# Expert rows in nine blocks per expert, three groups of three, in place of ten blocks in five items

**Profile.** How to read it: one execution, slowest core, us unless ns; L and a number is a source line. 1 busy time by engine, 2 the same in 40 slices (tenths; PEclk the granted TensorE clock), 3 DMA queues, 4 the chain that set the end, 5 groups by cost and what they waited for, 6 DMA issues and landing times. The chain is left out here.

```text
span 2929.4 us, 47015 instructions
## 1 busy us (share of the span) xinstructions
PE 2454.7 (84%) x15892; PEld 1790.5 (61%) x15892; DVE 1743.0 (60%) x4205; ACT 1330.3 (45%) x3308; POOL 837.2 (29%) x777
## 2 busy tenths in 40 slices
PE   5777699999995898798999999789678877747774
PEld 3555466666664777467899999656355555425553
DVE  6666688888885887430000000153589999957884
ACT  1222167777773455332222222123366666535763
POOL 1000056666663444520000000260121211114553
PEclk9999899999998999899999999899799999868996
DMA  3000000001003201611121212340100000010001
GB/s 75 1 0 0 28 31 30 32 29 32 29 22 130 85 32 49 181 48 33 61 67 61 66 60 66 83 119 19 31 19 18 17 20 14 6 35 19 19 15 51
DMA packets 134918, 126.86 MB, mean 43 GB/s; under 512 B 44416, under 2 KB 126151, under 8 KB 133880
## 3 DMA queue, kind: packets, MB, share of 16 engines
q1 hardware_dynamic: 120632, 103.99, 12.0%
q0 software_dynamic: 5760, 12.87, 1.5%
q10 hardware_dynamic: 8384, 8.24, 0.9%
HBM read 82.26 MB, written 40.95 MB: 42 GB/s over the span
## 5 line engine op out<-in xcount | busy, mean ns | idle before, releaser
L1824 DVE COPY ex_y<-ex_ps_y 112x512 f32<-112x512 f32 x40 | 27.6, 691 | 519.3 <-PE ex_ps_y L1791 519.3
L1791 PE MATMUL ex_ps_y<-moe_w,ex_hT 128*112 128x256 f32 x1280 | 282.9, 379 | 0.0
L1813 ACT ACTIVATE ex_hT<-ex_ps_h 128x448 f32<-128x448 f32 x160 | 86.9, 543 | 408.6 <-PE ex_ps_h L1781 408.6
L876 ACT ACTIVATE ca_es<-ca_scores,ca_nm 125x112 f32<-125x112 f32 x1024 | 257.4, 401 | 27.7 <-DVE ca_nm L735 27.5
L1781 PE MATMUL ex_ps_h<-ex_xT,moe_w 128*128 128x224 f32 x1280 | 251.6, 355 | 1.1 <-ACT ex_xT L1805 1.1
L1791 PEld LDWEIGHTS ex_ps_y<-moe_w,ex_hT 128*112 128x112 f32 x1280 | 223.4, 177 | 46.7
L1781 PEld LDWEIGHTS ex_ps_h<-ex_xT,moe_w 128*128 128x128 f32 x1280 | 244.4, 192 | 4.5 <-ACT ex_xT L1805 1.5
L1855 POOL DMA_INDIRECT co_rows<-expert_out,moe_batch_slots x64 | 63.7, 996 | 637.7 <-issue 637.7
L735 DVE TENSOR_REDUCE ca_nm<-ca_scores 125x8 f32<-125x896 f32 x192 | 198.8, 1075 | 44.2 <-PE ca_scores L824 44.1
L937 POOL TENSOR_TENSOR ca_folded<-ca_es 125x896 f32<-125x896 f32 x96 | 200.2, 2085 | 70.4 <-ACT ca_es L876 64.1
L824 PE MATMUL ca_scores<-ca_qm,ca_kT 64*125 64x448 f32 x768 | 179.7, 571 | 5.1 <-ACT ca_es L876 3.0
(11 more groups left out here) (469 smaller groups left out, 5834.5 us busy)
## 6 DMA issues: line engine op xcount, KB each, us to landing
moe_w<-L_ffn_moe_w SPq DMA_DIRECT2D x16, 1024.0 KB, 18.0
ca_ct<-ctx SPq DMA_DIRECT2D x32, 375.0 KB
expert_in<-ma_zeros SPq DMA_DIRECT2D x7, 1280.0 KB
ex_xr<-expert_in SPq DMA_DIRECT2D x40, 224.0 KB, 2.8
expert_out<-ex_y SPq DMA_DIRECT2D x40, 224.0 KB, 2.3
ck_ct<-ctx ACTq DMA_DIRECT2D x16, 375.0 KB
ck_ct<-ctx SPq DMA_DIRECT2D x16, 375.0 KB
lc_cx<-context_by_head SPq DMA_DIRECT2D x64, 64.0 KB
```

The costliest lines, as they stand in the source:

```text
L876: last = nc.scalar.activation(es[:, t, a * S:(a + 1) * S], ps_s[0:TN, 2 * i + h // 4, h % 4 * S:(h % 4 + 1) * S], ACT.Exp, bias=nm[:, t, a ...
L1791: last = nc.tensor.matmul(ps_y[p % 2][0:S, b * D:(b + 1) * D], hT[:, p % 2, f, b * S:(b + 1) * S], w2s[:, p // PER, f], start=f == 0, stop ...
L1813: nc.scalar.activation(hT[:, p % 2, 2 * h:2 * h + 2].rearrange("p f n -> p (f n)"), ps_h[h][:, 0:2 * R2], ACT.Gelu).then_inc(g_done[h], 1)
```

**Timings so far.**

| what | value |
|---|---|
| time, median of 3 | 2932.66 us (2920.24 to 2933.4) |
| time of the profiled execution | 2931.24 us |
| its span | 2929.4 us |
| mean granted TensorE clock | 0.931 |
| TensorE busy (matmul) | 2454.7 us, 84% |
| VectorE busy | 1743.0 us, 60% |
| ScalarE busy | 1330.3 us, 45% |
| the expert stage, by its TensorE instructions | about 1341 to 1880 us |

**Task.**

```python
cap = int(np.ceil(N * TOP_K / N_EXP * CAP_F))      # 3584 * 2 / 8 * 1.25 = 1120
...
exp_in = padded_tokens.reshape(N_EXP, cap, H)      # (8, 1120, 256)
act = jax.nn.gelu(jnp.einsum('ech,ehf->ecf', exp_in, moe_w1), approximate=False)
exp_out = jnp.einsum('ecf,efh->ech', act, moe_w2).reshape(N_EXP * cap, H)
```

**Patch.** Each expert's 1120 rows are cut into eight blocks of 128 and one of 96, and taken in three groups of three blocks (384, 384 and 352 rows), so that the stage has 24 groups in place of 40 items. A group is loaded and stored with two transfers, two blocks in the first and the last block in the second. Each of the eight hidden slices now has a PSUM bank of its own (three banks in turn), a GELU of its own and a signal of its own, where two slices shared them. Each block of the second layer has a PSUM bank, a copy to SBUF and a signal of its own, where the two blocks of an item shared them. The transposes of the two halves of the width go to two banks in place of one.

```diff
--- before.py
+++ after.py
@@ -1698,9 +1698,12 @@
 
 
 
-    R2 = 2 * S
-    PER = CAP // R2
+    BL = 3
+    R = BL * P
+    PER = -(-CAP // R)
+    LAST = CAP - (PER * BL - 1) * P
     FC = F // P
+    HB = 3
     UN = NE * PER
     with ExitStack() as own:
         sb = lambda n, s, d=FP32: own.enter_context(nc.sbuf_tensor("ex_" + n, s, d))
@@ -1708,20 +1711,18 @@
         sem = own.enter_context(semaphores(nc, "ex_"))
         two = lambda n: [sem(f"{n}{i}") for i in range(2)]
         aff = [sb(m, [P, DC]) for m in ("weight", "bias")]
-        xr = sb("xr", [S, 2, 2, D])
-        xT = sb("xT", [P, 2, DC, R2])
-        hT = sb("hT", [P, 2, FC, R2])
-        y = sb("y", [S, 2, 2, D])
-        ps_t = pb("t")
-        ps_h = [pb(f"h{i}") for i in range(4)]
-        ps_y = [pb(f"y{i}") for i in range(2)]
+        xr = sb("xr", [P, 2, BL, D])
+        xT = sb("xT", [P, 2, DC, R])
+        hT = sb("hT", [P, 2, FC, R])
+        y = sb("y", [P, 2, BL, D])
+        ps_t = [pb(f"t{i}") for i in range(DC)]
+        ps_h = [pb(f"h{i}") for i in range(HB)]
+        ps_y = [pb(f"y{i}") for i in range(BL)]
         affine, w_ready = sem("affine"), two("w_ready")
         x_ready, y_stored = two("x_ready"), two("y_stored")
-        t_done, xT_done, m2_done, y_done = sem("t_done"), sem("xT_done"), sem("m2_done"), sem("y_done")
-        h_done = [sem(f"h_done{i}") for i in range(4)]
-        g_done = [sem(f"g_done{i}") for i in range(4)]
+        t_done, xT_done, h_done, g_done, m2_done, y_done = (
+            sem(m) for m in ("t_done", "xT_done", "h_done", "g_done", "m2_done", "y_done"))
         U = 2 * PER
-        rows = lambda a: a[0:ROWS].rearrange("(u b s) n -> u s b n", b=2, s=S)
 
         def n(k, p):
             return U * k + p
@@ -1729,10 +1730,23 @@
         def turn(k, p):
             return PER * k + p // 2
 
-        def after(k, p, eng, s, back=1):
+        def after(k, p, eng, s, back=1, per=1):
 
             if not (isinstance(k, int) and n(k, p) < back):
-                eng.wait_ge(s, n(k, p) - back + 1)
+                eng.wait_ge(s, per * (n(k, p) - back + 1))
+
+        def rows_of(p, b):
+
+            return LAST if p % PER == PER - 1 and b == BL - 1 else P
+
+        def count(p):
+            return (BL - 1) * P + rows_of(p, BL - 1)
+
+        def at(a, k, p, b, blocks):
+
+            first = 2 * CAP * k + CAP * (p // PER) + R * (p % PER) + P * b
+            many = P if blocks > 1 else rows_of(p, b)
+            return a[bass.ds(first, blocks * many)].rearrange("(b s) n -> s b n", s=many)
 
         block = own.enter_context(nc.Block())
 
@@ -1744,53 +1758,57 @@
             def load(k, p):
                 if p % PER == 0 and later(k):
                     q = p // PER
-                    sp.wait_ge(m2_done, n(k, p) - PER)
+                    sp.wait_ge(m2_done, BL * (n(k, p) - PER))
                     sp.dma_start(w1s[:, q], w1[2 * k + q].rearrange("(c p) f -> p c f", p=P)).then_inc(w_ready[q], 16)
                     sp.dma_start(w2s[:, q], w2[2 * k + q].rearrange("(c p) n -> p c n", p=P)).then_inc(w_ready[q], 16)
                 after(k, p, sp, t_done, 2)
-                sp.dma_start(xr[:, p % 2], rows(xin)[n(k, p)]).then_inc(x_ready[p % 2], 16)
+                sp.dma_start(xr[:, p % 2, 0:BL - 1], at(xin, k, p, 0, BL - 1)).then_inc(x_ready[p % 2], 16)
+                sp.dma_start(xr[0:rows_of(p, BL - 1), p % 2, BL - 1:BL], at(xin, k, p, BL - 1, 1)).then_inc(x_ready[p % 2], 16)
 
             def store(k, p):
-                sp.wait_ge(y_done, n(k, p) + 1)
-                sp.dma_start(rows(yout)[n(k, p)], y[:, p % 2]).then_inc(y_stored[p % 2], 16)
+                sp.wait_ge(y_done, BL * n(k, p) + BL - 1)
+                sp.dma_start(at(yout, k, p, 0, BL - 1), y[:, p % 2, 0:BL - 1]).then_inc(y_stored[p % 2], 16)
+                sp.wait_ge(y_done, BL * n(k, p) + BL)
+                sp.dma_start(at(yout, k, p, BL - 1, 1), y[0:rows_of(p, BL - 1), p % 2, BL - 1:BL]).then_inc(y_stored[p % 2], 16)
 
             pipeline(sp, UN, [(store, 3), (load, 0)], U)
             for s in y_stored:
-                sp.wait_ge(s, 16 * (UN // 2))
+                sp.wait_ge(s, 32 * (UN // 2))
 
         @block.tensor
         def _(pe):
             def transposed(k, p):
-                pe.wait_ge(x_ready[p % 2], 16 * (turn(k, p) + 1))
+                pe.wait_ge(x_ready[p % 2], 32 * (turn(k, p) + 1))
                 after(k, p, pe, xT_done)
                 for i in range(DC):
-                    for b in range(2):
-                        last = nc.tensor.transpose(ps_t[:, i * R2 + b * S:i * R2 + (b + 1) * S],
-                                                   xr[:, p % 2, b, i * P:(i + 1) * P], c["ident"][0:S, 0:S])
+                    for b in range(BL):
+                        r = rows_of(p, b)
+                        last = nc.tensor.transpose(ps_t[i][:, b * P:b * P + r], xr[0:r, p % 2, b, i * P:(i + 1) * P], c["ident"][0:r, 0:r])
                 last.then_inc(t_done, 1)
 
             def up(k, p):
                 pe.wait_ge(xT_done, n(k, p) + 1)
                 if p % PER == 0 and later(k):
                     pe.wait_ge(w_ready[p // PER], 32 * k)
-                for h in range(4):
-                    after(k, p, pe, g_done[h])
-                    for j in range(2):
-                        f = 2 * h + j
-                        for i in range(DC):
-                            last = nc.tensor.matmul(ps_h[h][:, j * R2:(j + 1) * R2], w1s[:, p // PER, i, f * P:(f + 1) * P],
-                                                    xT[:, p % 2, i], start=i == 0, stop=i == DC - 1)
-                    last.then_inc(h_done[h], 1)
+                for f in range(FC):
+                    if not (isinstance(k, int) and FC * n(k, p) + f < HB):
+                        pe.wait_ge(g_done, FC * n(k, p) + f - HB + 1)
+                    for i in range(DC):
+                        last = nc.tensor.matmul(ps_h[(FC * p + f) % HB][:, 0:count(p)], w1s[:, p // PER, i, f * P:(f + 1) * P],
+                                                xT[:, p % 2, i, 0:count(p)], start=i == 0, stop=i == DC - 1)
+                    last.then_inc(h_done, 1)
 
             def down(k, p):
-                after(k, p, pe, y_done, 2)
-                for b in range(2):
+                for b in range(BL):
+                    r = rows_of(p, b)
+                    if not (isinstance(k, int) and n(k, p) < 1):
+                        pe.wait_ge(y_done, BL * (n(k, p) - 1) + b + 1)
                     for f in range(FC):
-                        if b == 0 and f % 2 == 0:
-                            pe.wait_ge(g_done[f // 2], n(k, p) + 1)
-                        last = nc.tensor.matmul(ps_y[p % 2][0:S, b * D:(b + 1) * D], hT[:, p % 2, f, b * S:(b + 1) * S],
+                        if b == 0:
+                            pe.wait_ge(g_done, FC * n(k, p) + f + 1)
+                        last = nc.tensor.matmul(ps_y[b][0:r, 0:D], hT[:, p % 2, f, b * P:b * P + r],
                                                 w2s[:, p // PER, f], start=f == 0, stop=f == FC - 1)
-                last.then_inc(m2_done, 1)
+                    last.then_inc(m2_done, 1)
 
             pipeline(pe, UN, [(transposed, 0), (down, 1), (up, 0)], U)
 
@@ -1800,28 +1818,29 @@
 
             def copy_t(k, p):
                 act.wait_ge(t_done, n(k, p) + 1)
-                after(k, p, act, h_done[3], 2)
+                after(k, p, act, h_done, 2, FC)
                 for i in range(DC):
-                    last = nc.scalar.activation(xT[:, p % 2, i], ps_t[:, i * R2:(i + 1) * R2], ACT.Identity,
+                    last = nc.scalar.activation(xT[:, p % 2, i, 0:count(p)], ps_t[i][:, 0:count(p)], ACT.Identity,
                                                 bias=aff[1][:, i:i + 1], scale=aff[0][:, i:i + 1])
                 last.then_inc(xT_done, 1)
 
             def gelus(k, p):
-                after(k, p, act, m2_done, 2)
-                for h in range(4):
-                    act.wait_ge(h_done[h], n(k, p) + 1)
-                    nc.scalar.activation(hT[:, p % 2, 2 * h:2 * h + 2].rearrange("p f n -> p (f n)"), ps_h[h][:, 0:2 * R2],
-                                         ACT.Gelu).then_inc(g_done[h], 1)
+                after(k, p, act, m2_done, 2, BL)
+                for f in range(FC):
+                    act.wait_ge(h_done, FC * n(k, p) + f + 1)
+                    nc.scalar.activation(hT[:, p % 2, f, 0:count(p)], ps_h[(FC * p + f) % HB][:, 0:count(p)], ACT.Gelu).then_inc(g_done, 1)
 
             pipeline(act, UN, [(copy_t, 0), (gelus, 0)], U)
 
         @block.vector
         def _(dve):
             def copy_y(k, p):
-                dve.wait_ge(m2_done, n(k, p) + 1)
                 if not (isinstance(k, int) and n(k, p) < 2):
-                    dve.wait_ge(y_stored[p % 2], 16 * turn(k, p))
-                nc.vector.tensor_copy(y[:, p % 2].rearrange("s b n -> s (b n)"), ps_y[p % 2][0:S, :]).then_inc(y_done, 1)
```

(5 more changed lines are left out.)

**Outcome.** Faster: a run takes 0.88% less time than it did.

| what | before | after |
|---|---|---|
| time, median of 5 | 2928.45 us (2920.24 to 2933.4) | 2906.0 us (2900.04 to 2907.59) |
| ratio after to before | | 0.9912, 95% interval 0.9894 to 0.993 |
| span of the profiled execution | 2929.4 us | 2904.3 us |
| mean granted TensorE clock | 0.931 | 0.929 |

The kernel is faster by 0.88% (0.70 to 1.06%), which is 26 us (20 to 31) of 2928 us. The two medians taken by themselves lie 22.4 us apart, inside that interval. The forecast was 2905 us.

A forecast was written before the change was run, and what follows sets the result against it. The prediction took TensorE to bound the expert stage. Its terms, -27.6 (second layer) - 2 (first layer) + 2 (waits) + 1 (first load), gave about -27 us, so 2905 us, range 2896 to 2918.

The forecast's parts named there:

- small terms: Expert stage, besides the second layer: 2 us off the first layer, 2 us added for waits, 1 us added for the first load.
- main term: Second layer of the expert stage: cost goes by block count, so eighty blocks becoming 72 takes off 27.6 us.
- the 2 us for waits: TensorE in the expert stage: about 100 more semaphore waits, estimated to add 2 us.
- the first layer's: First layer: 1280 instructions become 768 wider ones, weight load far below the matmul's pace; estimated 2 us less.
- the saving reaches the end of the kernel: Expert stage: time off TensorE's stream should come off the whole, as the combine stage begins only when experts are stored.
- the strongest way to end slower: Hidden slices: waits expose the weight load, 16 per group over 24 groups at 192 ns, 74 us, ending at 2980 us.
- the first load: Start of the expert stage: the first load brings three blocks in two transfers, not two in one, adding 1 us.

**Why the prediction was right, and where its small terms were not.**

The forecast was 2905 us, from a sum of -27 us. The time came out at 2906.0 us, and the ratio says 0.88% (0.70 to 1.06%), or 26 us (20 to 31), below the kernel before. That the two times agree within 1 us is in part luck: the forecast started from a median of 2932.66 us over three executions, and over five that median is 2928.45 us. What was right is the fall and its main term. Of the small terms, the 2 us for waits did not come, the first layer's was too large, and the clock at the stage's start was left out.

**The main cause: eight of the second layer's eighty blocks are gone, one for each expert.** Each block of rows is the stationary operand while the 256 output columns stream past it in 16 instructions. That costs 3.455 us (10.37 us for three blocks) whether the block holds 96, 112 or 128 rows: all three were measured, at 3.45, 3.45 and 3.46 us. Nine blocks per expert in place of ten take 24 x 10.37 = 248.9 us where 40 x 6.91 = 276.4 us were spent, 27.5 us less; the forecast said 27.6. That it is the count of blocks, and not the regrouping, was shown by a kernel with ten blocks of 112 rows in the new three groups: it took 0.9997 (0.9982 to 1.0012) of the time before, and 28.3 us more from the stage's first transpose to the next stage than the kernel with nine. The Trainium skill, in "TensorE: Matmul & The Clock Gate", under "Step-by-step: what each phase is for", says that one column of the moving operand enters per cycle and that the throughput is therefore set by those columns alone. By that rule a block that fills only part of the array costs as much as one that fills it, and the three block sizes agree. The cost of a column does not: these fp32 instructions take 0.8333 ns for each (table below), two cycles of the 2.4 GHz clock and not one.

**That the saving reaches the end of the kernel** was right. TensorE was busy for 100 of 100 us at a granted clock of 1.00 before and after, the stage ended 29.2 us earlier counted from its first transpose, and everything behind it took 1033.9 and 1034.2 us.

**The first layer: right sign, 1.3 us in place of 2, and a wrong reason.** The first layer multiplies by the first weights, with the token rows as moving columns. The prediction held that its weight load (192 ns) was level with the matmul's pace (189 ns) at 224 columns, and put 2 us on wider instructions. The pace of an instruction over the widths of the kernels before and after and of the three experiments shows no cost of that kind at 224 columns:

| columns | us for 32 instructions, start to start | ns each | less 0.8333 ns per column |
|---|---|---|---|
| 96 | 3.54 | 110.6 | 30.6 |
| 224 | 6.05 | 189.1 | 2.4 |
| 256 | 6.91 | 215.9 | 2.6 |
| 336 | 9.04 | 282.5 | 2.5 |
| 352 | 9.47 | 295.9 | 2.6 |
| 384 | 10.32 | 322.5 | 2.5 |
| 448 | 12.03 | 375.9 | 2.6 |

From 224 columns up, an instruction costs 0.8333 ns per column and about 2.5 ns besides. The 512 instructions that went are worth 512 x 2.5 ns = 1.3 us, and 8 x (2 x 10.32 + 9.47) = 240.9 us against 40 x 6.05 = 242.0 us shows about that. The Trainium skill, in "TensorE: Matmul & The Clock Gate", under "Wait — 56ns, not 53.3ns?", has the same fixed cost, about 2.5 ns per matmul at the full clock; the trace agrees with 2.4 to 2.6 ns from 224 columns up. The record of 190 ns for a weight load is how long one lasts, not how often one can start: in a kernel with nine blocks in five items, whose last item has 96 columns, a pair of load and matmul started every 111 ns (that kernel took 0.9931, 0.9907 to 0.9954, of the time before). The records for loads of 96, 112 and 128 columns, 163, 177 and 190 ns, point the same way: by an estimate from these three, a column adds about 0.84 ns and some 83 ns are the same for all, so 128 columns by themselves come to 108 ns. The Trainium skill, in "TensorE: Matmul & The Clock Gate", under "LDWEIGHTS (loading the stationary operand)", has a load take its number of columns divided by 1.2, in ns, which for 128 columns is an estimate of 107 ns. The measured spacing of 111 ns stands 4 ns above it; the recorded duration of 190 ns does not agree with it.

**The added waits cost nothing that shows, where 2 us had been forecast.** The prediction counted 19 semaphore waits of TensorE per group against 9 per item, about 100 more in all. By the kernels' text there are 22 per group and 12 per item, 528 against 480: it had left out three per group and per item, those for the loaded rows and for the transposed copy, and the surplus is 48. The second layer goes at 216.0 ns per instruction with 11 waits per group and went at 215.9 ns with 5 per item. With the new signals on the old sizes, 21 waits per item in place of 12, an item took the same 13.35 us, and the kernel took 0.9986 (0.9972 to 0.9999) of the time before. TensorE shows no idle time at these waits in the steady part of the stage. So the strongest way to end slower, 2980 us, did not come. It charged 192 ns, a whole weight load, for each of 384 waits at the hidden slices (16 in each of 24 groups), but the kernel before had 320 such waits already, so even at that price only 64 were new, or 12 us. What a wait would cost that does expose a weight load, no run shows.

**The start of the stage cost 1.4 us, where 1 us was forecast for the first load.** TensorE stood 8.89 us for that load (8.31 before), 0.6 us more. The other 0.8 us was not in the forecast: from the first transpose to the first matmul it was 2.93 us (2.12 before), as six transposes in place of four and two larger copies come first there. What the prediction left out is the low clock at the start, as windows of 3 us show (the first figure after the engines' busy times is the granted clock). Before:

```profile
1344.00:1347.00 3.00, 3.00 (x9) 2.71 (x9) 0.00 (x0) 0.85 (x2) 0.00 (x0) 0.50 0.03 12
1347.00:1350.00 3.00, 3.00 (x12) 2.79 (x12) 0.00 (x0) 0.68 (x2) 0.00 (x0) 0.66 0.00 0
1350.00:1353.00 3.00, 3.00 (x19) 2.91 (x18) 0.00 (x0) 1.11 (x3) 0.00 (x0) 1.00 0.00 0
```

After:

```profile
1347.00:1350.00 3.00, 2.16 (x4) 1.24 (x5) 0.00 (x0) 2.07 (x3) 0.00 (x0) 0.50 0.43 120
1350.00:1353.00 3.00, 3.00 (x9) 1.72 (x8) 0.00 (x0) 0.98 (x2) 0.00 (x0) 0.78 0.00 0
1353.00:1356.00 3.00, 3.00 (x11) 1.78 (x10) 0.00 (x0) 0.98 (x2) 0.00 (x0) 1.00 0.00 0
```

After the idle time at the stage's start, TensorE runs at the lower level (0.50, 1.2 GHz). Within the windows of 0.66 and 0.78 it rises to the full clock, at about 1349.1 us before and 1351.3 us after, which is 8.0 and 6.4 us after the first transpose. The first layer of the first item took 9.03 us against a steady 6.05 us before (3.0 us lost), and 12.14 against 10.32 us after (1.8 us lost): 1.2 us less, which happens to pay for most of the longer start. How much of that belongs to the change is open: with the new signals on the old sizes, whose first item has the same work as before, 2.5 us were lost where the kernel before lost 3.0.

The sum from the first transpose on is -27.5 (second layer) - 1.3 (first layer) + 0.8 (transposes and copies at the start) - 1.2 (low clock) + 0.2 (a little more time after the last matmul) = -29.0 us, for 29.2 us measured. With the first load's wait, 0.6 us longer, it is -28.4 us, for 28.6 measured. The two profiled spans differ by 25.1 us only, mostly because the stages ahead of this one ended 3.2 us later in the second. Their code is the same in all five kernels, and the last work ahead of the stage began at 1329.9 us before, at 1333.1 after, and at 1333.1, 1332.6 and 1331.4 us in the three experiments, the first of which has the old sizes. So this is likely scatter between single executions; its cause was not looked for. The ratio over five executions of each kernel gives 20 to 31 us and holds both numbers.

**What to carry to other kernels.**

Where rows are the stationary operand, a partly filled block cost as much as a full one (96 to 128 rows, 256 moving columns), so cut the rows into the fewest blocks. Where rows are the moving operand, their total count is what costs, and the grouping was worth only about 2.5 ns per instruction as long as each had 224 columns or more. Grouping still matters for the remainder: nine blocks with the last block alone in an item spent 8.6 us more in the first layer than three groups of three, on instructions of 96 columns that came at 111 ns and not at the 80 ns of their columns. Price a hidden operation by the pace of the stream around it, from start to start, and not by its recorded duration.

**What the runs showed of the hardware beyond what was expected.**

- A weight load of 128 columns is recorded with 190 ns, yet pairs of such a load and a matmul of 96 columns started every 111 ns. The records overlap: 1280 loads of 192 ns on average would fill 245.8 us end to end, and they were busy for 226.1 us. Whether two loads are really under way at a time, or a record includes some waiting, is not shown.
- Nine more semaphore waits per item, 21 for 12, none of which held TensorE up, left the item at 13.35 us.
- A kernel's busy share of weight loads fell from 90 to 75 of 100 us while the work done per time rose. Here it says how narrow the matmuls are, not how well the engine is used.
